# Expert stage of a routed feed-forward layer: output products two tiles behind, turned slots and weight copies two tiles ahead

**Trace summary.** One profiled execution on the slowest core, in us unless ns is written; L12 is line 12 of the kernel. 1 busy time (PEld: TensorE's weight loads), 2 busy tenths in 40 slices (PEclk: granted clock), 3 DMA queues, 4 the chain that ended last, 5 costly groups with the idle time before them and its releaser, 6 DMA issues.

```text
span 244.3 us, 6414 instructions
## 1 busy us (share of the span) xinstructions
PE 212.0 (87%) x2093; PEld 175.1 (72%) x2093; DVE 152.9 (63%) x519; ACT 140.2 (57%) x432; POOL 123.2 (50%) x259
## 2 busy tenths in 40 slices
PE   7889999999999999999869942788798998989980
PEld 7667777877777777777738631487798887879970
DVE  2589868787777778586784688234345554445811
ACT  2388879878898888798753540333433444444300
POOL 2744563856656554525365421735665555555322
PEclk9999999999999999999999985899999999999996
DMA  6796232150606500000000071211111111121053
GB/s 195 261 326 190 83 113 105 21 196 4 215 4 215 174 0 4 4 0 4 3 0 4 0 160 16 42 23 46 30 38 33 27 43 37 36 38 35 13 173 87
DMA packets 12817, 18.30 MB, mean 75 GB/s; under 512 B 1903, under 2 KB 8435, under 8 KB 12786
## 3 DMA queue, kind: packets, MB, share of 16 engines
q1 hardware_dynamic: 10946, 14.77, 19.3%
q0 software_dynamic: 1408, 2.58, 4.7%
q10 hardware_dynamic: 432, 0.54, 0.7%
HBM read 14.20 MB, written 4.01 MB: 75 GB/s over the span
## 4 chain that ended last, share of the span: by engine, by line
PE 70%; DVE 8%; DMA 6%; issue 5%; another core or an unknown queue 5%; ACT 2%; POOL 1%; SPq 1%; POOLq 1%; DVEq 1%; ACTq 0%
PE bank L977 13%; PE bank L798 11%; PE bank L788 9%; PE bank L770 8%; PE bank L830 8%; PE bank L772 6%; PE bank L987 5%; DMA pt_sb<-planes 2%; PE bank L807 2%; DMA vec_sb<-vectors 1%; DVE at_slot L1323 1%; DMA slot_sb<-table,slot_row 1%; PE bank L732 1%; PE bank L841 1%
## 5 line engine op out<-in xcount | busy, mean ns | idle before, releaser
L651 ACT ACTIVATE p_sb<-bank,neg_max 128x257 f32<-128x257 f32 x128 | 59.0, 474 | 17.3 <-DVE neg_max L1130 17.3
L977 PE MATMUL bank<-slot_ft,w_now 128*128 128x128 f32 x368 | 48.0, 277 | 7.8 <-issue 7.5
L977 PEld LDWEIGHTS bank<-slot_ft,w_now 128*128 128x128 f32 x368 | 44.6, 192 | 9.5 <-issue 8.9
L1130 DVE TENSOR_REDUCE neg_max<-bank 128x1 f32<-128x257 f32 x128 | 46.7, 418 | 6.4 <-PE bank L788 6.0
L660 ACT ACTIVATE pt_sb<-bank 128x512 f32<-128x512 f32 x64 | 35.0, 612 | 0.6 <-PE bank L798 0.6
L569 POOL DMA_INDIRECT planes<-y_sb,y_row x21 | 21.5, 1024 | 27.1 <-DVE slot_meta L1342 19.7
L1388 DVE TENSOR_TENSOR hid_ft<-silu_sb,bank 128x512 f32<-128x512 f32 x23 | 15.8, 687 | 30.6 <-PE bank L987 12.9
L798 PE MATMUL bank<-ident,p_sb 128*128 128x128 f32 x256 | 33.2, 273 | 0.0
L491 POOL TENSOR_TENSOR o_half<-o_masked 128x64 f32<-128x64 f32 x32 | 10.2, 318 | 44.2 <-DVE o_masked L1159 44.2
L699 ACT ACTIVATE slot_ft<-bank 128x128 f32<-128x128 f32 x23 | 6.4, 277 | 44.3 <-PE bank L966 36.6
L798 PEld LDWEIGHTS bank<-ident,p_sb 128*128 128x128 f32 x256 | 29.0, 141 | 0.3 <-issue 0.3
(11 more groups left out here) (188 smaller groups left out, 315.1 us busy)
## 6 DMA issues: line engine op xcount, KB each, us to landing
w_sb<-w SPq DMA_DIRECT2D x8, 512.0 KB, 4.8
ctx_sb<-ctx_keys SPq DMA_DIRECT2D x7, 512.0 KB, 4.1
wo_sb<-wo SPq DMA_DIRECT2D x8, 256.0 KB, 5.2
planes<-zero_rows SPq DMA_DIRECT2D x2, 512.0 KB, 7.5
pt_sb<-planes SPq DMA_DIRECT2D x4, 256.0 KB, 4.8
table<-rows_tok SPq DMA_DIRECT2D x4, 195.0 KB
out<-norm_tok SPq DMA_DIRECT2D x2, 256.0 KB, 2.3
x_tok<-x SPq DMA_DIRECT2D x1, 448.0 KB, 4.8
```

Source lines behind the costliest of these rows:

```text
L651: act.activation(p_sb[b % 2][:, g, :], s_bank[g][:, 0:SKV], ACT.Exp, bias=neg_max[b % 2][:, g:g + 1], accum_out=sum_last[:, 0, b, g:g + 1] ...
L977: last = pe.matmul(bank[2 * m + s % 2][:, tile(c)], w01_now[s % 2][:, m, tile(c)], slot_ft[s % 2][:], start=True, stop=True)
L1130: dve.tensor_reduce(neg_max[b % 2][:, g:g + 1], s_bank[g][:, 0:SKV], AX.X, ALU.max, negate=True).then_inc(max_ready, 1)
```

**Starting point.**

| | before |
| --- | --- |
| median of 3 runs | 245.31 us (245.02 to 245.78) |
| profiled execution | 246.36 us, span 244.3 us |
| TensorE products busy | 212.0 us (87%) |
| TensorE weight loads busy | 175.1 us (72%) |
| VectorE busy | 152.9 us (63%) |
| ScalarE busy | 140.2 us (57%) |
| GpSimd busy | 123.2 us (50%) |
| mean granted clock of TensorE | 0.97 |

**Reference program.**

```python
def _gmm(x, W, expert_onehot):
    return jnp.einsum('te,td,edf->tf', expert_onehot, x, W)
...
gate_logits = jnp.einsum('bsd,de->bse', inputs, gate_kernel)
weights, selected_experts = jax.lax.top_k(gate_logits, TOPK)
weights = jax.nn.softmax(weights.astype(jnp.float32), axis=-1).astype(dtype)
flat_sel = jnp.ravel(selected_experts)
sort_idx = jnp.argsort(flat_sel)
sorted_hidden = jnp.take(rep, sort_idx, axis=0)
...
layer_1 = _gmm(sorted_hidden, w0, onehot)
layer_2 = _gmm(sorted_hidden, w1, onehot)
intermediate = jax.nn.silu(layer_1) * layer_2
layer_3 = _gmm(intermediate, wo, onehot)
unsort = jnp.take(layer_3, jnp.argsort(sort_idx), axis=0)
combined = unsort * jnp.ravel(weights)[:, None]
out = jnp.sum(combined.reshape(-1, TOPK, D), axis=1)
...
x = x + _L0_ffn_ref(_layernorm(x, axis=-1), ...)
```

**Patch.** Output products run two tiles behind instead of one (tile 19 and 20 together in step 21). Tiles are turned and weights copied two tiles ahead, with three buffers for turned slots, weights and hidden tiles; the weights lie in the buffers of the attention's context. There are two output banks and one up bank. Later gathers are issued ahead of the scatter that they stood behind.

```diff
@@ -51,6 +51,7 @@
 TOPK = 2
 SLOT_TILES = (TOPK * TOK + E * 127) // 128
 SLOT_BUFS = 6
+AHEAD = 3
 Y_BUFS = 4
 
 
@@ -170,10 +171,10 @@
         table_loader = sb("table_loader", [128, 1])
         slot_sb = [sb(f"slot_sb{n}", [128, ROW]) for n in range(SLOT_BUFS)]
         slot_meta = sb("slot_meta", [128, SLOT_TILES, 2])
-        slot_ft = [sb(f"slot_ft{n}", [128, 128]) for n in range(2)]
+        slot_ft = [sb(f"slot_ft{n}", [128, 128]) for n in range(AHEAD)]
         silu_sb = [sb(f"silu_sb{n}", [128, F]) for n in range(2)]
-        w01_now = [sb(f"w01_now{n}", [128, 2, F]) for n in range(2)]
-        hid_ft = [sb(f"hid_ft{n}", [128, FC, 128]) for n in range(2)]
+        w01_now = [ctx_sb[n][:].rearrange("p b k -> p (b k)").rearrange("p (m f) -> p m f", f=F) for n in range(AHEAD)]
+        hid_ft = [sb(f"hid_ft{n}", [128, FC, 128]) for n in range(AHEAD)]
         y_sb = [sb(f"y_sb{n}", [128, D]) for n in range(Y_BUFS)]
         y_row = [sb(f"y_row{n}", [128, 1], U32) for n in range(Y_BUFS)]
         planes_sb = [pt_sb[c][:].rearrange("p t (n d) -> p (t n) d", d=D) for c in range(TOPK)]
@@ -303,6 +304,16 @@
             if b < 1 or i >= LATE_TILES[1]:
                 return None, None
             return ("turn", "queries")[(b - 1) % 2], i
+
+        def outputs(s):
+
+            if s < 2:
+                return range(0)
+            return range(s - 2, s - 1) if s < STORED else range(STORED - 2, STORED) if s == STORED else range(s - 1, s)
+
+        def y_part(s):
+
+            return bank[(5, 3)[s % 2]][:, 0:D]
 
         def slot_loads(s):
 
@@ -564,16 +575,20 @@
 
             last_row = pool.to_reg(TOPK * TOK - 1)
             pool.wait_ge(planes_cleared, 16 * TOPK)
+            for s in range(2):
+                pool.wait_ge(slot_turned, s + 1)
+                pool.wait_ge(meta_kept, s + 1)
+                gather(s + SLOT_BUFS)
             for s in range(STORED):
+                if s + 2 + SLOT_BUFS < SLOT_TILES:
+
+                    pool.wait_ge(slot_turned, s + 3)
+                    pool.wait_ge(meta_kept, s + 3)
+                    gather(s + 2 + SLOT_BUFS)
                 pool.wait_ge(y_ready, s + 1)
                 pool.indirect_dma_start(
                     planes, bass.IndirectOffsetOnAxis(y_row[s % Y_BUFS][:], 0), y_sb[s % Y_BUFS][:], None,
                     bounds_check=last_row, oob_is_err=False).then_inc(y_stored[s % Y_BUFS], 16)
-                if s + SLOT_BUFS < SLOT_TILES:
-
-                    pool.wait_ge(slot_turned, s + 1)
-                    pool.wait_ge(meta_kept, s + 1)
-                    gather(s + SLOT_BUFS)
 
             for n in range(2):
                 t = half_tiles(n)
@@ -693,34 +708,35 @@
             def slot_features(s):
 
                 act.wait_ge(slot_turned, s + 1)
-                if s >= 2:
-
-                    act.wait_ge(up_half_done, s - 1)
-                act.activation(slot_ft[s % 2][:], bank[7][:, 0:128], ACT.Copy).then_inc(slot_ft_ready, 1)
+                if s >= AHEAD:
+
+                    act.wait_ge(up_half_done, s - AHEAD + 1)
+                act.activation(slot_ft[s % AHEAD][:], bank[7][:, 0:128], ACT.Copy).then_inc(slot_ft_ready, 1)
 
             def gate_weights(s):
 
                 expert = act.value_load(tile_expert[0:1, s:s + 1], min_val=0, max_val=E - 1)
-                if s >= 2:
-
-                    act.wait_ge(gate_half_done, s - 1)
-                act.activation(w01_now[s % 2][:, 0, :], w01_sb[:, bass.ds(expert, 1), 0, :].rearrange("p e f -> p (e f)"),
+                if s >= AHEAD:
+
+                    act.wait_ge(gate_half_done, s - AHEAD + 1)
+                act.activation(w01_now[s % AHEAD][:, 0, :], w01_sb[:, bass.ds(expert, 1), 0, :].rearrange("p e f -> p (e f)"),
                                ACT.Copy).then_inc(gate_w_ready, 1)
 
             act.wait_ge(expert_in, 32 * E)
             act.wait_ge(tile_expert_ready, 1)
             gate_weights(0)
             slot_features(0)
+            gate_weights(1)
+            slot_features(1)
             for s in range(SLOT_TILES):
-                if s + 1 < SLOT_TILES:
-                    slot_features(s + 1)
                 act.wait_ge(gate_half_done, s + 1)
                 if s >= 2:
 
                     act.wait_ge(hid_ready, s - 1)
                 act.activation(silu_sb[s % 2][:], bank[s % 2][:], ACT.Silu).then_inc(silu_ready, 1)
-                if s + 1 < SLOT_TILES:
-                    gate_weights(s + 1)
+                if s + 2 < SLOT_TILES:
+                    slot_features(s + 2)
+                    gate_weights(s + 2)
 
 
         @block.tensor
@@ -970,21 +986,24 @@
                 if m == 0:
                     pe.wait_ge(slot_ft_ready, s + 1)
                 pe.wait_ge((gate_w_ready, up_w_ready)[m], s + 1)
-                if s >= 2:
-
-                    pe.wait_ge((silu_ready, hid_ready)[m], s - 1)
+                if m == 0 and s >= 2:
+
+                    pe.wait_ge(silu_ready, s - 1)
+                if m == 1 and s >= 1:
+
+                    pe.wait_ge(hid_ready, s)
                 for c in range(FC):
-                    last = pe.matmul(bank[2 * m + s % 2][:, tile(c)], w01_now[s % 2][:, m, tile(c)], slot_ft[s % 2][:],
+                    last = pe.matmul(bank[(s % 2, 2)[m]][:, tile(c)], w01_now[s % AHEAD][:, m, tile(c)], slot_ft[s % AHEAD][:],
                                      start=True, stop=True)
                 last.then_inc((gate_half_done, up_half_done)[m], 1)
 
             def project(s):
 
                 pe.wait_ge(hid_ready, s + 1)
-                if s >= 1:
-                    pe.wait_ge(y_ready, s)
+                if s >= 2:
+                    pe.wait_ge(y_ready, s - 1)
                 for c in range(FC):
-                    last = pe.matmul(bank[5][:, 0:D], hid_ft[s % 2][:, c, :],
+                    last = pe.matmul(y_part(s), hid_ft[s % AHEAD][:, c, :],
                                      wo_sb[:, bass.ds(expert[s], 1), c, :].rearrange("p e d -> p (e d)"),
                                      start=(c == 0), stop=(c == FC - 1))
                 last.then_inc(y_done, 1)
@@ -1009,20 +1028,20 @@
 
             load_expert(0)
             turn_slots(0)
+            turn_slots(1)
             for s in range(SLOT_TILES):
 
                 half_hidden(s, 0)
                 if s + 1 < SLOT_TILES:
                     load_expert(s + 1)
-                if s + 1 < SLOT_TILES:
-                    turn_slots(s + 1)
+                if s + 2 < SLOT_TILES:
+                    turn_slots(s + 2)
                 half_hidden(s, 1)
-                if s >= 1:
-                    project(s - 1)
-                if s > STORED:
-                    spread_late(s - 1)
+                for done in outputs(s):
+                    project(done)
             project(SLOT_TILES - 1)
-            spread_late(SLOT_TILES - 1)
+            for s in range(STORED, SLOT_TILES):
+                spread_late(s)
 
 
         @block.vector
@@ -1344,10 +1363,10 @@
             def up_weights(s):
 
                 expert = dve.value_load(tile_expert[0:1, s:s + 1], min_val=0, max_val=E - 1)
-                if s >= 2:
-
-                    dve.wait_ge(up_half_done, s - 1)
-                dve.tensor_copy(w01_now[s % 2][:, 1, :], w01_sb[:, bass.ds(expert, 1), 1, :].rearrange("p e f -> p (e f)")
+                if s >= AHEAD:
+
+                    dve.wait_ge(up_half_done, s - AHEAD + 1)
+                dve.tensor_copy(w01_now[s % AHEAD][:, 1, :], w01_sb[:, bass.ds(expert, 1), 1, :].rearrange("p e f -> p (e f)")
                                 ).then_inc(up_w_ready, 1)
 
             def place_late(s):
@@ -1368,27 +1387,29 @@
                     dve.wait_ge(y_stored[s % Y_BUFS], y_stores(s - Y_BUFS))
                 if s < STORED:
                     dve.tensor_copy(y_row[s % Y_BUFS][:], slot_meta[:, s, 1:2])
-                dve.tensor_scalar(y_sb[s % Y_BUFS][:], bank[5][:, 0:D], slot_meta[:, s, 0:1], None,
+                dve.tensor_scalar(y_sb[s % Y_BUFS][:], y_part(s), slot_meta[:, s, 0:1], None,
                                   ALU.mult).then_inc(y_ready, 1)
 
             dve.wait_ge(expert_in, 32 * E)
             dve.wait_ge(tile_expert_ready, 1)
             up_weights(0)
             keep_meta(0)
+            up_weights(1)
+            keep_meta(1)
             for s in range(SLOT_TILES):
-                if s + 1 < SLOT_TILES:
-                    keep_meta(s + 1)
-                    up_weights(s + 1)
                 dve.wait_ge(silu_ready, s + 1)
                 dve.wait_ge(up_half_done, s + 1)
-                if s >= 2:
-
-                    dve.wait_ge(y_done, s - 1)
-
-                dve.tensor_tensor(hid_ft[s % 2][:].rearrange("p c r -> p (c r)"), silu_sb[s % 2][:], bank[2 + s % 2][:],
+                if s >= AHEAD:
+
+                    dve.wait_ge(y_done, s - AHEAD + 1)
+
```

(8 more changed lines are left out.)

**After the run.** The edit cost 0.75% of the run time.

| | before | after |
| --- | --- | --- |
| median of 19 runs each | 245.05 us (243.51 to 246.35) | 246.78 us (245.30 to 249.68) |
| ratio | | 1.0075, 95% interval 1.0046 to 1.0103 |
| profiled execution, span | 246.36 us, 244.3 us | 244.4 us, 242.5 us |

The kernel became 0.75% slower; 235.0 us was forecast. Six of the 19 executions after, and none before, took over 1.5% longer than the fastest execution of their kernel (a slow state), but the other thirteen have a median of 246.27 us, still 1.2 us above the kernel before. The profiled execution after was quicker than all 19 timed ones of its kernel, and the one before (246.36 us) slower than all 19 of its own. So the two traces show where the ten expected microseconds went, but a difference of two microseconds between them is not a result.

What follows compares the result with a forecast made beforehand. TensorE's expert-stage steps, held mostly by the gate-weight copy, were taken to bound the kernel: -12.1 us, less 0.8, 0.5 and 0.5 (the last at the end) given back, about -10.3, hence 235.0 us, between 232.8 and 239.0.

Steps and rivals of the forecast that it cites:

- all 22 steps run at 2.79 us: Expert stage: with the gate-weight copy two tiles ahead, 22 steps take 60.5 us instead of 72.6, so -12.1 us.
- What held TensorE was the copy of the gate weights: Expert stage: steps averaged 3.30 us instead of 2.79, mostly held by ScalarE's copy of the next tile's gate weights.
- GpSimd needs 2.6 of the 2.79 us per tile, so it fits: Expert stage: one gather and one scatter take GpSimd about 2.6 us per tile, which fits narrowly.
- For VectorE the prediction counted about 2.5 us per tile: Expert stage: VectorE needs about 2.5 us per tile, which fits narrowly.
- The first term: Start of the expert stage: tile 1 must land before the first product, about +0.8 us with its turn.
- The second: First two steps of the expert stage: some 0.5 us of waiting, where the later gathers land.
- One up bank could make the next up products wait: Expert stage: VectorE's copies make the hidden tile 0.6 us late; step 3.4 us, kernel about 247 us; slower given 0.04.

**Why the prediction was wrong.**

**The main cause.** What held the steps of the expert stage was not the order of TensorE's products but the arrival of its completion signals, the semaphore updates that let the next engine start. While GpSimd issued gathers and scatters in a row with 0.3 us between them, these came up to 2.3 us behind the recorded end of the products (in the kernel after, output products recorded to 192.99 were signalled at 195.29). The change left gather and scatter in every step. With the gathers of tiles 9 to 22 left out, the changed kernel took 238.69 us instead of 246.78; with the scatters left out instead, 237.00 us; with the later gathers left out of the kernel before, that one took 235.02 us instead of 245.49. In all three a step took 2.79 us, and the updates that the trace holds for these steps stand within 0.02 us of the recorded ends. So the pairs of gather and scatter cost about 10.5 us in the old order and 8.1 us in the new one, which hides 2.4 us of them. Without the later gathers the new order is 3.7 us slower than the old one, and 3.0 of these lie at the start: 11.46 us from the first turn to the up products of tile 2, against 8.45. The sum, 1.3 us slower, is the difference of 246.78 and 245.49 taken apart; measured side by side it was 1.7 us.

**The step that failed: with the copy of the gate weights two tiles ahead, all 22 steps run at 2.79 us.** The prediction had read 2.79 us from one step in which nothing waited (220.48 to 223.27), put the rest of the mean step of 3.30 us down mostly to that copy, and counted every step at 2.79 us once it was out of the way. The pace was right: both kernels keep it in every step without their later gathers. It was no oddity of that place either, as in the kernel before the steps from tile 2's up products on took 2.79, 4.17, 2.79 and 4.37 us: late signals hit about every second one. In the step that was read GpSimd issued too (a gather at 220.84, a scatter at 222.12), but there the gate products and the turn were signalled on time, and late (by 1.23 and 0.43 us) were only the up and output products, which the next gate products do not wait for. What failed is the belief that moving the copy takes the wait away. In the two traces the steps from tile 2 to tile 17 took 3.22 us each after and 3.36 before: 2.1 us gained in fifteen steps, where 15 x (3.36 - 2.79) = 8.6 us had been counted on.

**What held TensorE was the copy of the gate weights.** This was right as the last link and wrong as the cause. The copy that ended at 196.65 in the kernel before, just ahead of the gate products at 196.75, stands third in ScalarE's order, behind the next tile's turned slots and the silu:

```profile
194.35 0.27 PE L966 MATMUL bank<-ident,slot_sb 128*128 128x128 f32 x1
...
195.30 0.28 ACT L699 ACTIVATE slot_ft<-bank 128x128 f32<-128x128 f32 x1 [2.22 <-PE bank L966]
...
195.47 0.59 ACT L721 ACTIVATE silu_sb<-bank 128x512 f32<-128x512 f32 x1
```

The turn (TensorE's transpose of the next tile's slots) is recorded to 194.62 and its semaphore was updated at 195.27: of the 2.22 us that ScalarE stood idle, 0.65 lie behind the recorded end. With the later gathers left out the same copy, one tile ahead as before, was done in time and nothing waited for it. Moving it two tiles ahead removed a symptom; the same lateness then showed at the hidden tile, and with two up banks and one output bank at the output bank (249.75 us).

**GpSimd needs 2.6 of the 2.79 us per tile, so it fits.** By busy time it does. But at that density its DMAs follow each other with 0.3 us between, and what that does to another engine's signals was put at nothing. With the scatters left out and the gathers kept, or the other way round, GpSimd issues one DMA per step and every step takes 2.79 us, so in the steps neither kind does it alone. Closeness alone does not do it either: near the end of the kernel after two scatters stand 0.30 us apart (227.93 and 229.21), and TensorE's updates beside them stand within 0.02 us of the recorded ends. (For VectorE the prediction counted about 2.5 us per tile; the means of its five rows add up to 1.8. Nothing hung on it.)

The Trainium skill, in "SBUF — State Buffer", section "Who interferes with whom", says that "DMA never contends with a compute engine" and that TensorE waits for nobody there. That is about ports, and the products themselves were 0.89 us per group of four at the full clock, with the pairs and without; by that rule alone a step would be 2.79 us beside gathers and scatters too. The measured 3.22 us decides.

**The start costs 0.8 us and 0.5 us.** The first term came out: the first gate products began 1.47 us behind the first turn instead of 0.70, as tile 1 had to land. The second was mis-sized: from the first turn to the up products of tile 2 the time rose from 8.36 to 11.49 us, 3.1 us in all. The second turn ahead of the first products isn't what sets this: with the products put first the kernel took 247.53 us and TensorE stood idle for 3.87 us a little later. It is the train of gathers, nine in a row, that holds the signals: with six at the start instead, and the rest of TensorE's order as changed, this stretch took 9.04 us. The clock fell a second time in it. Windows of the kernel after (busy us by engine, then the granted clock, DMA share, GB/s):

```profile
150.00:160.00 10.00, 7.36 (x32) 4.55 (x33) 2.37 (x9) 3.32 (x7) 6.66 (x7) 0.67 0.19 39
160.00:170.00 10.00, 9.23 (x64) 8.91 (x64) 4.31 (x12) 3.76 (x9) 3.16 (x4) 0.81 0.11 22
```

In the kernel before, the granted clock was 0.77 and 1.00 in the same windows. In the kernel after TensorE had waited 0.98 us for tile 1 ahead of its second turn; from 157.0 to 163.7 the clock was 0.50, that is 1.2 instead of 2.4 GHz. But this didn't set the length of the start: in the changed kernel without the later gathers, which keeps the train of nine, the clock was 0.50 only from 159.2 to 162.4, and the same stretch took 11.46 us.

**One up bank could make the next up products wait.** This rival, a step of 3.4 us and a kernel of 247 us, came close in number (3.22 and 246.78 us) and named the right wait, but by luck: its reason was VectorE's queue of copies, and VectorE was idle for 2.75 us ahead of the hidden tile.

**What stays open.** Why gather and scatter together hold the signals isn't settled, and no run put them in one step with more time between them. The product records carry modelled ends, so part of the delay could be late products. Not all of it: of the updates at 195.29 and 195.38 the second is for four gate products behind the first, and four products never took less than 0.89 us in these traces. Taken in that order, the first group (output products) had ended by 194.49, at least 0.8 us before its signal. The Trainium skill, in "Perfetto Trace Analysis", section "Per-engine timelines", says that the profiler estimates the end of a product and that its semaphore is updated once PSUM has acknowledged the bytes. Where the signals were on time, the estimate agrees with the trace: in the run without the later gathers the products ended at 197.55 and the silu began at 197.58.

**What to carry to other kernels.**

A step in which nothing waited shows an engine's pace, not what holds the other steps: before counting on that pace, follow the wait back along the queue of the engine that ended it (here from the weight copy to the silu, the turned slots and a signal that came late). Where a consumer sits idle and starts well after its producer's record ends, ask what delays the signal before reordering the work: leaving one suspect out of both kernels, old and new, prices it in each. More buffers and more distance move a late signal's wait from one place to the next (weight copy, hidden tile, output bank) and may have a price at the start.

**What the hardware showed that was not expected.**

- With gathers and scatters of 128 rows on GpSimd 0.3 us apart, TensorE's semaphore updates came up to 2.3 us behind the recorded end of the products (192.99 and 195.29). With one such DMA per step they were on time: without the later gathers a silu began 0.03 us behind the recorded end of its products.
- ScalarE's updates were not late in the same steps: between 165 and 215 us of the kernel after, those of the turned slots stand 0.01 us behind the recorded ends.
- A train of nine gathers at the start delays TensorE's signals as well: with the first gate products moved ahead of the second turn, gate products recorded to 160.42 were answered at 164.39, behind the last gather.
